# The last tile of each superblock: VectorE turns its gathered rows in 32x32 blocks, in place of TensorE and ScalarE

## The chip, the cores and the metric

The kernel runs on one core of a Trainium2 chip. The metric is the device time of one execution, in microseconds. Its engines run their own instruction streams and meet at semaphores: TensorE (PE; PEld is its weight load), VectorE (DVE), ScalarE (ACT), GpSimd (POOL) and SyncE (SP).

## The reference

A recommendation tower. For each of 2048 samples, 26 tables give one row of 128 numbers each; with the bottom features that makes 27 vectors. All 351 dot products of pairs of them, and the bottom features, go through three dense layers. All is float32.

```python
e = jnp.stack([tbl_0[ids[:, 0]], tbl_1[ids[:, 1]], ..., tbl_25[ids[:, 25]]], axis=1)
all_emb = jnp.concatenate([r_bottom_output[:, None, :], e], axis=1)
gram = jnp.einsum('bfd,bgd->bfg', all_emb, all_emb)
z = gram[:, _TRIU_I, _TRIU_J]
h = jnp.concatenate([z, r_bottom_output], axis=1)
h = jnp.maximum(h @ W_top1 + b_top1, 0.0)
h = jnp.maximum(h @ W_top2 + b_top2, 0.0)
y = h @ W_top3
```

## The kernel before, in words

The batch is cut into 4 superblocks (NSB) of 512 samples, each of 4 tiles (ROWS, numbered r = 0 to 3) of 128 samples. Tiles 0 and 1 are the first half (h = 0), tiles 2 and 3 the second (h = 1).

Most features are gathered: for each tile GpSimd issues one indirect DMA per table (L265), 20 for a tile of the first half and 21 for one of the second, which fetches 128 rows, a row per partition, into `rows[:, r, k + 1, :]`. Feature 0 is the bottom row, which SP loads (L239). GpSimd goes through the tiles in order, and begins tile r of the next superblock when ScalarE has copied its indices (`copy_indices`, L411), which ScalarE does behind its copy of gram unit (r, 0), after TensorE has raised `rows_used[r]` (L535). The remaining tables of a half (6 or 5, "hot") are held in SBUF and are picked with one-hot matrices: VectorE makes these (`make_onehot`, L363), TensorE multiplies (`pick_hot`, L503 and L504) and ScalarE copies the result (L427).

What the pair products need is the transposed form: `embT[d, tile % 2, sample, feature]`, with the 128 numbers of a vector along the partitions. The gathered rows lie with the samples along the partitions. In groups of four features (FGROUPS; six groups a tile: a tile of the second half has five of 4 and one of 2, the first group with the bottom row) TensorE transposes them into PSUM (`transpose_rows`, L517), into one of the two halves of the ring `featP`, and ScalarE copies them to embT (`copy_rows`, L437; for group 0 also to botT, L436). One embT slot serves tiles 0 and 2, the other tiles 1 and 3.

From embT, TensorE makes the pair products of a tile in 8 units of 16 samples (`gram_unit`, L531), in a ring of two banks `gramP`. ScalarE copies all four 32-partition groups of units 0 to 3 of tiles 0 and 2; of all other units ScalarE copies two groups and VectorE the other two (`copy_gram`, L271; `shared`, L319).

Then the tower of a half (`tower`, L176): the products are put in order by transposes (pairs L554, pairsT L563), then hidden1 (L572, L576), hidden2 (L583) and y (L589), with copies by VectorE (L307) and ScalarE.

The order of the work is written out by hand as one list, and each of TensorE, VectorE and ScalarE walks through its part of it in that order. `half(s, h, more)` (L183) is: `matrices(h)`, then the steps of `tower(h)` with the steps of the other half's `start` (its picks, and the transposes of its first tile) put between them. `matrices(h)` (L167) is the 8 gram units of the half's first tile, with the groups of its second tile between them (group u - 1 behind unit u), then the 8 gram units of the second tile. For h = 1 these are gram(2,0), gram(2,1), rows(3,0), gram(2,2), rows(3,1), ... gram(2,6), rows(3,5), gram(2,7), gram(3,0), ... gram(3,7). Ahead of a half VectorE makes the first two one-hot pairs of the next `start` (L389).

At the first unit of a tile, TensorE waits until ScalarE has copied all of the tile's features (L524 to L527):

```python
for side in range(2):
    its = [x for x in FEAT[side::2] if x in HOT_OF[r // 2] or x[:2] == ("rows", r)]
    fb, fk = used(FEAT, s, its[-1])
    pe.wait_ge(feat_free[fb], fk + 2)
```

Of the kernel before, what the change touches and what calls it, by code (L numbers as in the profile page):

```python
# [5 lines left out]
P = 128  # L6
# [21 lines left out]
ROWS = 4  # L28
# [6 lines left out]
UNITS = GPR // GU  # L35
# [11 lines left out]

FGROUPS = [[list(range(f, min(f + 4, 1 + len(g)))) for f in range(0, 1 + len(g), 4)] for g in GATHERED]
MAX_ROWS = 1 + max(len(g) for g in GATHERED)


def w1_rows():
# [11 lines left out]
def dlrm_tower(nc, bottom, ids, hot_ids, tables, w1, b1, w2, b2, w3, out):  # L64
# [7 lines left out]
    with ExitStack() as ctx:  # L72
        def sb(name, shape, dt=F32):
            return ctx.enter_context(nc.sbuf_tensor(name, shape, dt))
# [4 lines left out]
        def sem(name):  # L79
            return ctx.enter_context(nc.semaphore(name))  # L80

        idx_all = sb("idx_all", [P, NSB, ROWS, MAX_ROWS - 1], U32)
        idx_cur = sb("idx_cur", [P, ROWS, MAX_ROWS - 1], U32)
        rows = sb("rows", [P, ROWS, MAX_ROWS, P])
        hot_hi = [sb(f"hot_hi_{n}", [HP, CUT[n], P], F32R) for n in range(NHOT)]
# [4 lines left out]
        embT = sb("embT", [P, 2, P, 32])  # L90
        botT = sb("botT", [P, 2, HALF])
        gram = sb("gram", [P, NJ, 2 * GPR])
# [41 lines left out]
        rows_in = [[sem(f"rows_in_{r}_{g}") for g in range(len(FGROUPS[r // 2]))] for r in range(ROWS)]  # L134
        bottom_in = [sem(f"bottom_in_{r}") for r in range(ROWS)]
        rows_used = [sem(f"rows_used_{r}") for r in range(ROWS)]
        onehot_ready = sem("onehot_ready")
        onehot_used = sem("onehot_used")
        ids_full = [sem(f"ids_full_{b}") for b in range(2)]
# [2 lines left out]
        gram_full = [sem(f"gram_full_{b}") for b in range(2)]  # L142
# [24 lines left out]
        def matrices(h):  # L167

            groups = [("rows", 2 * h + 1, g) for g in range(len(FGROUPS[h]))]
            steps = []  # L170
            for u in range(UNITS):
                steps += [("gram", 2 * h, u)] + groups[u - 1:u] * (u > 0)
            steps += groups[UNITS - 1:]
            return steps + [("gram", 2 * h + 1, u) for u in range(UNITS)]
# [19 lines left out]
        GRAM = [("gram", r, u) for r in range(ROWS) for u in range(UNITS)]  # L194
# [5 lines left out]
        def used(ring, s, item):  # L200

            u = ring.index(item)
            return u % 2, s * len(ring[u % 2::2]) + u // 2

        def hot_at(h, n):

            return h * len(PICKED[0]) + PICKED[h].index(n)
# [104 lines left out]
        def on_vector(step):  # L312


            return step in VECTOR_STEPS

        def shared(r, u):

            return r % 2 == 1 or u >= UNITS // 2  # L319

        @block.vector
        def _(dve):
            nc.vector.memset(embT[:, :, :, NF:32], 0.0).then_inc(consts_ready, 1)
            nc.vector.memset(zrow[:, NSLOT:, :], 0.0).then_inc(consts_ready, 1)
            nc.vector.memset(gram[(Q - 1) * 32:P, :, :], 0.0).then_inc(consts_ready, 1)
            nc.vector.memset(hot_idf[:].bitcast(F32), 0.0).then_inc(idf_zero, 1)
            dve.wait_ge(ident_ready, 1)
            nc.vector.tensor_copy(perm[:], ident[:].rearrange("p (q i) -> p i q", q=Q)).then_inc(consts_ready, 1)
            nc.vector.tensor_copy(identR[:], ident[:]).then_inc(consts_ready, 1)
            dve.wait_ge(hot_ids_in, 16)  # L330
            dve.wait_ge(idf_zero, 1)
            nc.vector.tensor_copy(hot_idf[0:2 * NHOT, :, :].rearrange("p s b -> p (s b)"),
                                  hot_int).then_inc(consts_ready, 1)
            dve.wait_ge(rowid_ready, len(rowid))

            def split(k, n):

                dve.wait_ge(hi_ready, k + 1)
                nc.vector.tensor_tensor(hot_lo[n][:].rearrange("p c d -> p (c d)"), staging[n],  # L339
                                        hot_hi[n][:].bitcast(F32).rearrange("p c d -> p (c d)"),  # L340
                                        ALU.subtract).then_inc(lo_ready, 1)

            def make_onehot(s, h, n, first=False):


                at = PICKED[h].index(n)
                b, k = used(IDS, s, (h, at // 2))
                if at % 2 == 0:
                    dve.wait_ge(ids_full[b], k + 1)
                if at == 0 and not first:  # L350

                    fb, fk = used(FEAT, s, ("hot", 1 - h, NHOT - 1))
                    dve.wait_ge(feat_full[fb], fk + (1 if h == 1 else 1 - len(FEAT[fb::2])))
                m = CUT[n] // PARTS
                for k in range(PARTS):
                    if at >= 2:

                        if k < PARTS - 1:
                            dve.wait_ge(onehot_used, s * NPICKED + (hot_at(h, n - 2) + 1))
                        else:  # L360
                            fb, fk = used(FEAT, s, ("hot", h, n - 2))
                            dve.wait_ge(feat_full[fb], fk + 1)
                    nc.vector.tensor_tensor(  # L363
                        onehot[:, at % 2, k, 0:m, :],
                        idsP[0:HP, b, at % 2, :].unsqueeze(1).to_broadcast([HP, m, HALF]),
                        rowid[CUT[n]][:, k * m:(k + 1) * m].unsqueeze(2).to_broadcast([HP, m, HALF]),
                        ALU.is_equal).then_inc(onehot_ready, 1)

            def run(steps):
                for s, step in steps:  # L370
                    kind, h, n = step
                    if kind == "hot" and n + 2 in PICKED[h]:
                        make_onehot(s, h, n + 2)
                    elif kind == "gram" and shared(h, n):
                        b, k = used(GRAM, s, step)
                        dve.wait_ge(gram_full[b], k + 1)
                        copy_gram(nc.vector, b, h, n, 1).then_inc(gram_free[b], 1)
                    elif kind in ("pairs", "pairsT", "hidden1", "hidden2") and on_vector(step):
                        b, k = used(POST, s, step)
                        dve.wait_ge(post_full[b], k + 1)  # L380
                        if kind == "hidden1" or kind == "hidden2":
                            dve.wait_ge(weights_in, 16 * NWEIGHTS)
                        copy_post(nc.vector, b, *step).then_inc(post_free[b], 1)

            def superblock(s, more):
                for h in range(2):
                    if h == 0 or more:

                        for n in PICKED[1 - h][:2]:  # L389
                            make_onehot(s + h, 1 - h, n)  # L390
                    run(half(s, h, more))

            for b in range(2):
                dve.sem_inc(feat_free[b], 1)
                dve.sem_inc(gram_free[b], 2)
                dve.sem_inc(post_free[b], 1)
            for k, n in enumerate(LOADED):
                if n in PICKED[0]:
                    make_onehot(0, 0, n, first=True)
                split(k, n)  # L400
            with dve.Fori(0, NSB - 1) as s:
                superblock(s, True)
            superblock(NSB - 1, False)
# [70 lines left out]
        def _(pe):  # L474
# [45 lines left out]
            def gram_unit(s, r, u):  # L520
                b, k = used(GRAM, s, ("gram", r, u))
                if u == 0:

                    for side in range(2):  # L524
                        its = [x for x in FEAT[side::2] if x in HOT_OF[r // 2] or x[:2] == ("rows", r)]
                        fb, fk = used(FEAT, s, its[-1])
                        pe.wait_ge(feat_free[fb], fk + 2)  # L527
                pe.wait_ge(gram_free[b], 2 * k + 2)
                for m in range(GU):
                    at = (GU * u + m) * Q  # L530
                    last = nc.tensor.matmul(gramP[0:GRAM_ROWS, b, m * Q * NJ:(m + 1) * Q * NJ],  # L531
                                            embT[:, r % 2, at:at + Q, :].rearrange("p b f -> p (b f)")[:, 0:GRAM_ROWS],
                                            embT[:, r % 2, at:at + Q, 1:NF], start=True, stop=True)
                    if u == m == 0:
                        last.then_inc(rows_used[r], 1)  # L535
                last.then_inc(gram_full[b], 1)
# [120 lines left out]
```

## Time and profile before

| what | value |
|---|---|
| time, median of 2 runs | 450.92 us (450.46 to 451.39) |
| span of the profiled execution, first to last instruction | 448.5 us; 2.4 us less than that median |
| TensorE busy | 381.0 us, 85% |
| VectorE busy | 191.2 us, 43% |
| ScalarE busy | 187.8 us, 42% |
| GpSimd busy | 313.7 us, 70% |
| TensorE's mean granted clock | 0.943 of full |

The span runs from the first to the last instruction of one profiled execution. The time of a run holds a little more, what lies around the span. Register, branch and DMA-issuing instructions do not count as busy, and a busy TensorE is not one at its peak, as its matmuls are pipelined. In a timeline row stand start, duration, engine, line, operation, how many in a row (x), and in brackets the idle time before it and what ended it. A float32 matmul is two records.

### The profile page before, as it was taken

The numbers are of one execution on the slowest core, as the hardware profiler recorded it, in microseconds if no ns is written. First come the engines' busy times: TensorE is split into PE (matmuls) and PEld (weight loads), VectorE is DVE, ScalarE is ACT, GpSimd is POOL, SyncE is SP. The second block draws the span as 40 slices with busy tenths as digits, with TensorE's granted clock in tenths as the row PEclk, the third lists the DMA queues.
The fourth block names the chain that finished last, engine by engine and source line by source line (L and its number), as shares of the span: only waits on it lengthen the run. The fifth ranks groups of instructions, "written<-read, shape, count | busy, mean of one in ns | idle before, by whom it ended". The sixth has DMA issues, their size and how long they took to land.

```text
span 448.5 us, 7790 instructions
## 1 busy us (share of the span) xinstructions
PE 381.0 (85%) x2748; PEld 354.8 (79%) x2748; DVE 191.2 (43%) x357; ACT 187.8 (42%) x663; POOL 313.7 (70%) x336
## 2 busy tenths in 40 slices
PE   1434999995999979995999979995999979996787
PEld 0434899984999879984999879985999879986775
DVE  6552657233571527224472437315373336410221
ACT  1223484345452554335542454426442354426331
POOL 4877777777777777777777777777777777777200
PEclk9976999997999989998899989999799989999799
DMA  5442622222222222222222212212222222222000
GB/s 108 155 158 86 186 73 54 53 60 53 61 54 53 60 58 52 53 52 58 57 54 51 58 52 57 53 51 58 59 53 53 53 53 55 54 53 54 23 1 0
DMA packets 17189, 27.93 MB, mean 62 GB/s; under 512 B 8082, under 2 KB 10650, under 8 KB 17172
## 3 DMA queue, kind: packets, MB, share of 16 engines
q0 software_dynamic: 10496, 21.52, 18.9%
q1 hardware_dynamic: 6676, 6.18, 4.5%
q8 instruction: 11, 0.18, 0.2%
q14 instruction: 6, 0.05, 0.0%
HBM read 27.67 MB, written 0.01 MB: 62 GB/s over the span
## 4 chain that ended last, share of the span: by engine, by line
POOL 68%; issue 23%; PE 5%; DMA 1%; ACT 1%; POOLq 0%; DVE 0%; DVEq 0%
POOL rows L265 68%; PE gramP L531 2%; PE postP L576 1%; DMA idx_all<-ids 1%; PE postP L583 1%; DMA rows<-table,idx_cur 1%; PE postP L572 0%; PE featP L517 0%; PE postP L554 0%; ACT zrow L271 0%; POOLq L72 0%; PE postP L589 0%; PE postP L563 0%; ACT zT L271 0%; ACT idx_cur L411 0%
## 5 line engine op out<-in xcount | busy, mean ns | idle before, releaser
L265 POOL DMA_INDIRECT rows<-table,idx_cur x328 | 312.8, 954 | 103.6 <-issue 99.6
L531 PE MATMUL gramP<-embT 128*122 128x104 f32 x1024 | 129.9, 284 | 0.7
L363 DVE TENSOR_TENSOR onehot<-idsP,rowid 125x1024 fp32r<-125x1024 f32 (+1 forms) x88 | 110.0, 1292 | 47.0 <-PE featP L504 25.7
L531 PEld LDWEIGHTS gramP<-embT 128*122 128x122 f32 x1024 | 125.0, 200 | 4.1 <-ACT gram L271 2.8
L503 PE MATMUL featP<-onehot,hot_hi 125*128 125x256 f32 x376 | 100.7, 304 | 10.1 <-DVE hot_lo L339 7.9
L271 ACT COPY gram<-gramP 32x104 f32<-32x104 f32 x320 | 75.3, 235 | 48.7 <-PE gramP L531 45.7
L504 PE MATMUL featP<-onehot,hot_lo 125*128 125x256 f32 x376 | 95.6, 290 | 0.0
L517 PE MATMUL featP<-ident,rows 128*128 128x128 f32 x344 | 57.4, 289 | 44.0 <-DMA rows<-table,idx_cur 29.8
L271 DVE COPY gram<-gramP 32x104 f32<-32x104 f32 x192 | 51.4, 268 | 94.5 <-PE gramP L531 93.2
L503 PEld LDWEIGHTS featP<-onehot,hot_hi 125*128 125x128 f32 x376 | 74.9, 199 | 11.6 <-issue 9.9
L437 ACT COPY embT<-featP 128x512 f32<-128x512 f32 x96 | 53.0, 557 | 66.6 <-PE featP L517 65.9
L517 PEld LDWEIGHTS featP<-ident,rows 128*128 128x128 f32 x344 | 42.3, 149 | 48.1 <-issue 36.2
L504 PEld LDWEIGHTS featP<-onehot,hot_lo 125*128 125x128 f32 x376 | 74.9, 199 | 0.3
L427 ACT COPY embT<-featP 128x128 f32<-128x128 f32 x88 | 26.6, 409 | 73.0 <-PE featP L504 73.0
L576 PE MATMUL postP<-zT,w_sb 128*128 128x256 f32 x192 | 46.6, 379 | 0.0
L576 PEld LDWEIGHTS postP<-zT,w_sb 128*128 128x128 f32 x192 | 36.4, 190 | 5.0
L307 DVE TENSOR_SCALAR h2T<-postP,b_sb 128x256 f32<-128x256 f32 x16 | 7.0, 479 | 68.2 <-PE postP L583 68.2
L583 PE MATMUL postP<-h1T,w_sb 128*128 128x256 f32 x128 | 29.2, 380 | 0.1
L583 PEld LDWEIGHTS postP<-h1T,w_sb 128*128 128x128 f32 x128 | 23.7, 190 | 3.4 <-ACT h1T L309 0.5
L307 DVE TENSOR_SCALAR h1T<-postP,b_sb 128x256 f32<-128x256 f32 x16 | 7.0, 479 | 33.8 <-PE postP L576 33.8
L572 PE MATMUL postP<-botT,w_sb 128*128 128x256 f32 x64 | 19.2, 381 | 0.2 <-ACT zT L271 0.2
L420 ACT CAST hot_hi<-rows 125x1024 fp32r<-125x1024 f32 (+1 forms) x6 | 6.7, 1116 | 26.9 <-DMA rows<-table 26.9
(32 smaller groups left out, 141.3 us busy)
## 6 DMA issues: line engine op xcount, KB each, us to landing
rows<-table,idx_cur POOLq DMA_INDIRECT x328, 2.5
rows<-table SPq DMA_DIRECT2D x4, 500.0 KB
rows<-table SPq DMA_DIRECT2D x2, 625.0 KB
rows<-bottom SPq DMA_DIRECT2D x16, 64.0 KB, 1.8
w_sb<-w SPq DMA_DIRECT2D x1, 1024.0 KB
w_sb<-w SPq DMA_DIRECT2D x1, 512.0 KB
idx_all<-ids SPq DMA_DIRECT2D x1, 168.0 KB, 3.7
y<-yrow SPq DMA_DIRECT2D x8, 1.0 KB
```

Of the source, the lines that this page charges most:

```text
L265: nc.gpsimd.indirect_dma_start(rows[:, r, k + 1, :], None, tables[t], bass.IndirectOffsetOnAxis(ap=idx_cur[:, r, k:k + 1], axis=0),).then_ ...
L271: return nc.vector.tensor_copy(dst, src) if eng is nc.vector else nc.scalar.copy(dst, src)
L363: nc.vector.tensor_tensor(onehot[:, at % 2, k, 0:m, :], idsP[0:HP, b, at % 2, :].unsqueeze(1).to_broadcast([HP, m, HALF]), rowid[CUT[n]][: ...
L427: last = nc.scalar.copy(embT[:, tile, :, 1 + NCOLD + n], featP[:, b, tile, :])
L437: nc.scalar.copy(embT[:, r % 2, :, feats[0]:feats[-1] + 1], featP[:, b, 0:len(feats), :].rearrange("p f b -> p b f")).then_inc(feat_free[b ...
L503: nc.tensor.matmul(acc, hot_hi[n][:, k * m + c, :], columns, start=first, stop=False)
L504: lo = nc.tensor.matmul(acc, hot_lo[n][:, k * m + c, :], columns, start=False, stop=end)
L517: last = nc.tensor.transpose(featP[:, b, m, :], rows[:, r, f, :], ident[:])
L531: last = nc.tensor.matmul(gramP[0:GRAM_ROWS, b, m * Q * NJ:(m + 1) * Q * NJ], embT[:, r % 2, at:at + Q, :].rearrange("p b f -> p (b f)")[: ...
L572: nc.tensor.matmul(bank, w1_sb[:, 3, col], botT[:, h, :], start=True, stop=False)
L576: last = nc.tensor.matmul(bank, w1_sb[:, part, col], zT[:, part, :], start=False, stop=part == 2)
L583: last = nc.tensor.matmul(postP[:, b, o * HALF:(o + 1) * HALF], w2_sb[:, k, o * P:(o + 1) * P], h1T[:, k, :], start=k == 0, stop=k == H1 / ...
```

## The change

For tile 3 (TURNED) of each superblock only group 0, the bottom row and three gathered features, still goes by TensorE and ScalarE. The other five groups, 18 features, VectorE transposes out of `rows` straight into embT, in blocks of 32x32: one instruction takes 32 samples (partitions), the features of a group and 32 of the 128 numbers. Inside an instruction the samples run fastest on the write side, one element every 32. VectorE does this behind its copy of gram(2,7) and ahead of that of gram(3,0), after a wait for the last unit of tile 1, which read the same embT slot, and for the gathers of each group. TensorE's gram(3,0) waits for all five groups. The ring of `featP` has 30 entries a superblock in place of 35.

```diff
+TURNED = ROWS - 1
...
+        rows_turned = sem("rows_turned")
...
             groups = [("rows", 2 * h + 1, g) for g in range(len(FGROUPS[h]))]
+            if 2 * h + 1 == TURNED:
+                groups = groups[:1]
             steps = []
...
+            def turn_rows(s, g):
+
+                feats = FGROUPS[TURNED // 2][g]
+                f, end = feats[0], feats[-1] + 1
+                dve.wait_ge(rows_in[TURNED][g], (s + 1) * (16 * len(feats)))
+                for b in range(0, P, 32):
+                    for d in range(0, P, 32):
+                        last = nc.vector.transpose(
+                            embT[d:d + 32, TURNED % 2, b:b + 32, f:end].rearrange("p b f -> p f b"),
+                            rows[b:b + 32, TURNED, f:end, d:d + 32])
+                last.then_inc(rows_turned, 1)
+
             def run(steps):
                 for s, step in steps:
                     kind, h, n = step
+                    if step == ("gram", TURNED, 0):
+                        gb, gk = used(GRAM, s, ("gram", TURNED - 2, UNITS - 1))
+                        dve.wait_ge(gram_full[gb], gk + 1)
+                        for g in range(1, len(FGROUPS[TURNED // 2])):
+                            turn_rows(s, g)
...
                 if u == 0:
 
+                    if r == TURNED:
+                        pe.wait_ge(rows_turned, (s + 1) * (len(FGROUPS[r // 2]) - 1))
                     for side in range(2):
```

## Rows read from the trace of the kernel before

**Rows 1.** The page: span, TensorE in 40 slices, its clock, and the chain by engine.

```profile
span 448.5 us, 7790 instructions
...
PE   1434999995999979995999979995999979996787
...
PEclk9976999997999989998899989999799989999799
...
POOL 68%; issue 23%; PE 5%; DMA 1%; ACT 1%; POOLq 0%; DVE 0%; DVEq 0%
```

**Rows 2.** Waits of GpSimd: us in total, times, longest us.

```profile
POOL rows L265 <- issue: 99.6, 327, 0.3
POOL rows L265 <- ACT idx_cur L411: 4.0, 1, 4.0
```

**Rows 3.** The gathers of L265: duration in ns, starts in us; time to landing.

```profile
L265 POOL DMA_INDIRECT rows<-table,idx_cur x328: 940/944/2082, 5.6 to 417.1; - x164
...
DMA to landing us min/median/max: 2.4/2.5/5.4
```

**Rows 4.** Timeline of TensorE, 300 to 325 us: tile 3 of the third superblock.

```profile
301.95 1.85 PE L531 MATMUL gramP<-embT 128*122 128x104 f32 x16
...
309.94 0.65 PE L517 MATMUL featP<-ident,rows 128*128 128x128 f32 x4 [1.91 <-DMA rows<-table,idx_cur]
...
314.98 1.11 PE L517 MATMUL featP<-ident,rows 128*128 128x128 f32 x4 [3.56 <-DMA rows<-table,idx_cur]
...
317.50 0.63 PE L517 MATMUL featP<-ident,rows 128*128 128x128 f32 x2
317.93 7.25 PE L531 MATMUL gramP<-embT 128*122 128x104 f32 x62
```

**Rows 5.** Timeline of TensorE, 255 to 270 us: tile 1 of the same superblock.

```profile
263.72 0.78 PE L517 MATMUL featP<-ident,rows 128*128 128x128 f32 x4 [2.61 <-DMA rows<-table,idx_cur]
```

**Rows 6.** Windows: busy us (instructions) of each engine, granted clock, DMA share, GB/s.

```profile
264.10:267.50 3.40, 3.40 (x19) 3.40 (x18) 0.54 (x2) 1.43 (x4) 2.49 (x4) 0.50 0.18 48
...
311.90:318.70 6.80, 3.72 (x18) 3.72 (x19) 0.65 (x3) 1.48 (x5) 4.97 (x7) 0.50 0.19 48
...
320.00:340.00 20.00, 20.00 (x170) 19.79 (x169) 14.31 (x28) 9.68 (x40) 15.12 (x17) 1.00 0.22 56
340.00:360.00 20.00, 19.76 (x133) 17.59 (x131) 5.87 (x8) 7.10 (x23) 15.12 (x17) 1.00 0.20 53
```

**Rows 7.** Timeline of VectorE, 300 to 325 us.

```profile
302.02 5.68 DVE L363 TENSOR_TENSOR onehot<-idsP,rowid 125x1280 fp32r<-125x1280 f32 x4 [1.65 <-PE idsP L486]
308.07 0.55 DVE L271 COPY gram<-gramP 32x104 f32<-32x104 f32 x2 [0.37 <-PE gramP L531]
...
319.36 0.55 DVE L271 COPY gram<-gramP 32x104 f32<-32x104 f32 x2 [1.06 <-PE gramP L531]
```

**Rows 8.** Timeline of ScalarE, 300 to 321 us: its copy of gram(2,0).

```profile
302.98 0.99 ACT L271 COPY gram<-gramP 32x104 f32<-32x104 f32 x4 [1.06 <-PE gramP L531]
```

**Rows 9.** Groups of VectorE by form: busy us, mean ns, idle us before.

```profile
L363 DVE TENSOR_TENSOR onehot<-idsP,rowid 125x1024 fp32r<-125x1024 f32 x64 | 75.9, 1219 | 26.3 <-PE featP L504 25.7
L363 DVE TENSOR_TENSOR onehot<-idsP,rowid 125x1280 fp32r<-125x1280 f32 x24 | 34.4, 1484 | 20.7 <-PE idsP L486 20.7
...
L271 DVE COPY zrow<-postP 128x64 f32<-128x64 f32 x8 | 1.7, 212 | 0.0
...
L328 DVE COPY perm<-ident 128x128 f32<-128x128 f32 x1 | 0.2, 163 | 0.0
```

**Rows 10.** Timeline of VectorE, 327 to 331 us: four copies to zrow, 40 to 64 elements.

```profile
329.86 0.55 DVE L271 COPY zrow<-postP 128x40 f32<-128x40 f32 x4
```

**Rows 11.** Groups of ScalarE by form: busy us, mean ns, idle us before.

```profile
L437 ACT COPY embT<-featP 128x512 f32<-128x512 f32 x80 | 47.4, 592 | 66.4 <-PE featP L517 65.9
...
L436 ACT COPY botT<-featP 128x128 f32<-128x128 f32 x16 | 4.6, 286 | 1.0 <-PE featP L517 0.8
...
L437 ACT COPY embT<-featP 128x256 f32<-128x256 f32 x8 | 3.1, 383 | 0.1
L437 ACT COPY embT<-featP 128x128 f32<-128x128 f32 x8 | 3.1, 382 | 0.1
```

## The prediction

> **What bounds the kernel now.** I read the chain that ended last first. The reader is to see that GpSimd's gathers at L265 carry 68% of it and that "issue", the short gap behind each gather, carries another 23% [rows 1]. The waits of GpSimd say the same: 327 gaps of 0.3 us, and a single wait on another engine, 4.0 us at the start [rows 2]. So 328 gathers follow one another every 0.95 + 0.30 = 1.25 us, from 5.6 to 417.1 us, each landing about 2.5 us after its issue [rows 3]. A superblock is 82 gathers, so its period is 82 x 1.25 = 102.4 us. Behind the last gather stand some 30 us of work on the last tile.
>
> Next I asked how far TensorE is from becoming the bound, since the row of slices has it near full everywhere but at a few dips [rows 1]. The timeline of TensorE in the third superblock shows what a dip is: it waits 1.91 and 3.56 us for gathers of tile 3 [rows 4], and 2.61 us for those of tile 1 [rows 5]. After each, its granted clock is at the half level (1.2 GHz) for a stretch, 311.9 to 318.7 and 264.1 to 267.5 us. Between the dips it is full: 20.00 and 19.76 of 20 us busy at the full clock [rows 6]. So TensorE has little in hand: per superblock about 8 us of waits and a few us of half clock. A stall of well over 10 us in each superblock makes TensorE, not the gathers, the bound. That is the point on which this prediction turns.
>
> **The change part by part.** All of it happens between gram(2,0) and gram(3,0), which is where I follow the third superblock.
>
> *Removed.* TensorE loses 18 transposes a superblock, ScalarE five copies (four of 128x512 and one of 128x256). Units 2 to 7 of tile 2 no longer stand behind gathers. What that gives: TensorE starts gram(2,0) at 301.95 [rows 4]; ScalarE copies all of units 0 to 3, 0.99 us each, beginning at 302.98 [rows 8], and with group 0 between them (two copies, 0.592 and 0.286 us [rows 11], 0.9 together) it is through unit 3 at 302.98 + 4 x 1.0 + 0.9 = 307.9. Unit 5 needs unit 3's buffer, so units 5, 6 and 7 run from 307.9 to 310.6 at 0.9 us each (two units took 1.85 [rows 4]). VectorE's four one-hots end at 307.7 [rows 7], in time. VectorE copies its half of unit 7 (0.55 us [rows 7]) and is free at about 311.2, that is 9.25 us after gram(2,0) began.
>
> *Added on VectorE.* In program order the turning stands behind the copy of gram(2,7) and ahead of that of gram(3,0), and TensorE's gram(3,0) waits for all of it. So nothing of TensorE's work lies beside it; only gathers not yet landed can hide it, and the last of them lands at 317.5 [rows 4]. It is 16 instructions for each of five groups, 64 of 32 partitions x 128 elements and 16 of 32 x 64: 80 a superblock, 320 in all. The trace shows no such operation. Its nearest rows:
> - The two gram copies that VectorE makes per unit, 32 and 26 partitions x 104 elements, write two different groups of 32 partitions and take 0.55 us together, 0.275 each, one behind the other [rows 7]. An element costs (1484 - 1219) / 256 = 1.04 ns [rows 9]. This makes 0.275 + 24 x 0.00104 = 0.300 us for 128 elements and 0.233 for 64.
> - Lower end: the four copies to zrow (40 to 64 elements, all on the same partitions) take 0.55 us together, though the longest alone is 0.212 [rows 9, 10]: they overlap, one every (0.55 - 0.21) / 3 = 0.113, or 0.06 plus the elements. This makes 0.20 and 0.13 us.
> - Upper end: the turned block is written one 4-byte element every 128 bytes. ScalarE's copies into the same embT show what such writes can cost: 128 single elements take 382 ns, as long as 256 in pairs (383), where 128 side by side take 286 [rows 11]. At two element times each, VectorE would need 0.433 and 0.300 us.
> A gain is excluded, as each instruction moves its elements at some cost and what they replace was already hidden behind gathers.
>
> I take the gram copies, the nearest row: they too are of 32 partitions, change the group of 32 from one to the next, as the inner loop over d does, and stand between waits. So the turning costs 64 x 0.300 + 16 x 0.233 = 22.9 us a superblock.
>
> The single-element writes are where the Trainium skill speaks against this change. "SBUF — State Buffer", Specifications, says that SBUF is read and written in lines of 16 bytes and that every step to a new line pays; ScalarE's 382 against 286 ns agrees. One row of VectorE stands the other way, on the read side: perm<-ident reads 128 elements in 128-byte steps and takes 163 ns [rows 9]. By the row the sum stays; by the rule it is the first rival below. The Trainium skill also has a price for a transpose, 311 ns for 128x128 of a narrower type ("VectorE: DVE Perf Modes", The three transpose paths); no run here shows it, and my estimate by it, with 311 and 244 ns in place of 300 and 233, would be 509 us.
>
> *The stall and what follows.* In the first superblock, gram(3,0) starts 9.25 + 22.9 + 0.2 (a hand-over, my allowance) = 32.35 us after gram(2,0). Before, VectorE's copy of unit 7 began at 319.36 [rows 7], so TensorE went to gram(3,0) at 319.3, 17.35 after. That is 15.0 us later. TensorE's clock will again be at the half level when it resumes; before, the half clock after the wait cost (318.7 - 314.98) / 2 = 1.9 us, all of it ahead of gram(3,0); now it falls behind. So TensorE is 15.0 + 1.9 = 16.9 us late.
>
> By tile 1 of the next superblock it gets back the 2.61 us of wait and the half clock of 3.4 / 2 = 1.7 us there, 4.3 together. At the next tile 3 it comes late with all gathers landed, and pays the same 16.9 again: the 5.5 us of waits there are already in the 17.35. Each further superblock adds 16.9 - 4.3 = 12.6. Sum: 16.9 + 3 x 12.6 = 54.7 us. In general it is 4D - 36.9, where D is the turning of one superblock.
>
> *Who else waits.* Behind TensorE's new wait stand gram(3), the tower of the second half and the next superblock's first picks; behind VectorE's instructions only copies that need gram(3). rows_used[3] comes later by the lateness, and with it SP's bottom load and ScalarE's copy of the indices. GpSimd asks for those of tile 3 only 61 gathers, 76 us, later. The lateness in the third superblock is 16.9 + 2 x 12.6 = 42 us, so the gathers still run unbroken to 417. ScalarE's saving hides behind TensorE.
>
> The profiled span is 448.5 us; the median of the two runs, 450.92, is 2.4 more. So 448.5 + 54.7 + 2.4 = 505.6 us.
>
> **The rivals.**
> 1. *Half-rate writes.* D = 64 x 0.433 + 16 x 0.300 = 32.5 us; late by 26.5, then 22.2 more each time: 93 us, 544 us. For it ScalarE's rows, against it VectorE's strided read. The lateness in the third superblock would be 71 us, just under the 76.
> 2. *Overlapping instructions.* D = 64 x 0.20 + 16 x 0.13 = 14.9 us, so 22.7 in sum: 473.6 us. For it the zrow copies, against it the gram copies, which change partitions as these do.
> 3. *No accumulation.* TensorE's 100% hides room that I don't see, it catches up within a superblock, and only the last one shows: 450.9 + 16.9 = 468 us. Against it the full clock and full slices.
> 4. *Not slower.* VectorE between gram(2,7) and gram(3,0) works at its element rate alone, 1.04 ns each with nothing per instruction: D = 64 x 0.133 + 16 x 0.067 = 9.6 us. TensorE is 3.6 us late, under the 4.3 that it gets back, so only the last superblock pays: 454.5 us. This decides from D below 11.5, or 0.15 us for 128 elements, where 4D - 36.9 passes 9 us. No row of VectorE has so small a fixed part.
>
> **How the numbers follow.** Forecast 0.40, half rate 0.30, overlapping 0.13, no accumulation 0.07, not slower 0.05, and 0.05 for what I have not thought of. About 2% is what a measurement of this kernel can tell from no change. Slower by more than that holds in all cases but the fourth and some of the rest: 0.93; within 2%: 0.06; faster: 0.01, since gathers and the last tile's work would still stand. The range reaches from the one-off stall, 467, past the half rate, 548.
>
> **What would show each step.** The transpose's mean and its count, 320; its sum in a superblock, 23 us; TensorE's wait on VectorE in front of gram(3,0), four times, each some 20 us, where the waits on gathers vanish after the first superblock; the last gather still issued near 417; VectorE's busy time up by 90 us; the chain's end on TensorE and VectorE. The prediction is wrong if the transposes lie under 0.15 us or overlap, if the four stalls do not add up, or if GpSimd begins to wait.

## The result and the profile after

The changed kernel takes 536.21 us (median of 2 runs, 535.76 to 536.67), the kernel before 450.92: a ratio of 1.188, interval 1.183 to 1.194. The profiled execution has a span of 534.8 us, 86.3 more than before. The page of the changed kernel: TensorE and GpSimd in 40 slices, TensorE's granted clock, and the chain that ended last, by engine.

```profile
span 534.8 us, 7844 instructions
...
PE   0609999900699999920499999930399999940287
...
POOL 5877777777777777777777777777777200000000
PEclk9858999965699999975699999985599999985599
...
PE 60%; DVE 22%; ACT 7%; DMA 5%; issue 4%; SPq 2%; DVEq 0%; ACTq 0%
```

GpSimd, 91% of the chain with its gaps before [rows 1], has left it. TensorE has four deep holes where it had shallow dips. What ends them stands in its waits (us in total, times, longest). Before, the first of them was the wait for gathers:

```profile
PE featP L517 <- DMA rows<-table,idx_cur: 29.8, 11, 3.6
```

In the changed kernel that one has gone altogether, and VectorE's transposes stand in its place:

```profile
PE gramP L554 <- DVE embT L380: 123.3, 4, 30.9
PE featP L538 <- ACT embT L448: 14.8, 5, 13.5
PE featP L524 <- DVE hot_lo L343: 7.9, 1, 7.9
```

The gathers themselves have not moved. This is the answer to [rows 3], for the changed kernel; the last begins at 417.5 us, where it was 417.1:

```profile
L269 POOL DMA_INDIRECT rows<-table,idx_cur x328: 940/944/2018, 5.4 to 417.5; - x164
```

The timeline of TensorE in the third superblock, against [rows 4]: gram(2,0) begins at 343.95, units 2 to 7 run through with two short waits for ScalarE, and then comes the hole.

```profile
343.95 1.85 PE L554 MATMUL gramP<-embT 128*122 128x104 f32 x16
345.64 0.60 PE L538 MATMUL featP<-ident,rows 128*128 128x128 f32 x4
346.07 1.05 PE L554 MATMUL gramP<-embT 128*122 128x104 f32 x8
347.28 1.10 PE L554 MATMUL gramP<-embT 128*122 128x104 f32 x8 [0.15 <-ACT gram L275]
348.94 3.86 PE L554 MATMUL gramP<-embT 128*122 128x104 f32 x32 [0.56 <-ACT gram L275]
383.65 6.55 PE L554 MATMUL gramP<-embT 128*122 128x104 f32 x41 [30.85 <-DVE embT L380]
```

VectorE in the same stretch, against [rows 7]: its copy of unit 7, then 80 transposes without a gap, then the wait for gram(3,0).

```profile
352.83 0.55 DVE L275 COPY gram<-gramP 32x104 f32<-32x104 f32 x2 [0.34 <-PE gramP L554]
353.41 30.10 DVE L380 STREAM_TRANSPOSE embT<-rows 32x128 f32<-32x128 f32 x80
385.66 0.55 DVE L275 COPY gram<-gramP 32x104 f32<-32x104 f32 x2 [2.15 <-PE gramP L554]
```

The two forms of the transpose (busy us, mean ns):

```profile
L380 DVE STREAM_TRANSPOSE embT<-rows 32x128 f32<-32x128 f32 x256 | 98.1, 383 | 3.8
...
L380 DVE STREAM_TRANSPOSE embT<-rows 32x64 f32<-32x64 f32 x64 | 17.7, 276 | 0.9
```

And two windows, against [rows 6]: from 4.1 us into the hole to 3.9 us beyond it the granted clock is at the half level (the number ahead of the DMA share); from then to the next hole it is full.

```profile
356.90:387.60 30.70, 3.95 (x19) 3.96 (x20) 26.37 (x76) 0.96 (x5) 23.08 (x26) 0.50 0.19 54
387.60:476.30 88.70, 85.64 (x648) 80.02 (x647) 39.30 (x82) 40.96 (x152) 23.54 (x25) 1.00 0.07 20
```

Where the 86 us came from can be read from the starts of gram(2,0). Before: 97.7, 199.5, 301.9 and 403.8 us; after: 98.4, 221.1, 343.9 and 465.9. TensorE begins gram(2,0) of the last superblock 62.1 us late, 20.5 for each of three superblocks and 0.7 from the start. There it loses 24.2 more: from gram(2,0) to gram(3,0) it takes 39.5 us in place of 17.7, and from there to the end 29.4 in place of 27.0. That is all: 62.1 + 24.2 = 86.3.

### The profile page after: what moved, and what is told of

The parts are those of the page before. It is cut to its first block, busy times and chain, and to the rows that moved or that the text cites. A ratio compares the mean times of both kernels' runs of the same rounds, so it can differ in the third digit from the quotient of the medians.

```text
span 534.8 us, 7844 instructions
## 1 busy us (share of the span) xinstructions
PE 369.6 (69%) x2676; PEld 343.3 (64%) x2676; DVE 307.1 (57%) x677; ACT 177.7 (33%) x643; POOL 314.3 (59%) x336
## 4 chain that ended last, share of the span: by engine, by line
PE 60%; DVE 22%; ACT 7%; DMA 5%; issue 4%; SPq 2%; DVEq 0%; ACTq 0%
DVE embT L380 21%; PE gramP L554 19%; PE featP L524 8%; PE featP L525 8%; PE postP L599 8%; PE postP L606 5%; DMA rows<-table 5%; ACT gram L275 4%; PE featP L538 4%; PE postP L595 3%; PE postP L577 2%; PE postP L612 1%; PE postP L586 1%; SPq L222 1%; PE idsP L507 1%
## 5 line engine op out<-in xcount | busy, mean ns | idle before, releaser
L554 PEld LDWEIGHTS gramP<-embT 128*122 128x122 f32 x1024 | 122.4, 197 | 132.6 <-issue 95.1
L380 DVE STREAM_TRANSPOSE embT<-rows 32x128 f32<-32x128 f32 (+1 forms) x320 | 115.7, 362 | 4.8
L458 ACT COPY embT<-featP 128x512 f32<-128x512 f32 (+2 forms) x76 | 42.2, 560 | 36.9 <-PE featP L538 36.2
L538 PE MATMUL featP<-ident,rows 128*128 128x128 f32 x272 | 42.0, 275 | 14.8 <-ACT embT L448 14.8
L538 PEld LDWEIGHTS featP<-ident,rows 128*128 128x128 f32 x272 | 32.6, 144 | 16.9 <-issue 15.8
```

The lines of the kernel that those rows point to most:

```text
L380: last = nc.vector.transpose(embT[d:d + 32, TURNED % 2, b:b + 32, f:end].rearrange("p b f -> p f b"), rows[b:b + 32, TURNED, f:end, d:d + 32])
L458: nc.scalar.copy(embT[:, r % 2, :, feats[0]:feats[-1] + 1], featP[:, b, 0:len(feats), :].rearrange("p f b -> p b f")).then_inc(feat_free[b ...
L538: last = nc.tensor.transpose(featP[:, b, m, :], rows[:, r, f, :], ident[:])
```

## The experiments

Each alters the changed kernel; the diffs hold the lines that matter. With D for the time of one superblock's turning, the sum of the prediction is 448.5 + 4D - 36.9 for the span. The last, e7_beside, was timed against the kernel before in three rounds; the others ran once, with a profile, and their times are 1.8 us above the spans given here.

**Writing side by side (e1_flat).**

```diff
-                            embT[d:d + 32, TURNED % 2, b:b + 32, f:end].rearrange("p b f -> p f b"),
+                            flat[d:d + 32, f - 4:end - 4, b:b + 32],
```

> Each turned block is written side by side into a scratch tile in place of every 32nd element of embT; the products of tile 3 are then made of what embT held. Changed kernel: a 128-element transpose takes 383 ns and starts every 397, a 64-element one 276 and 290, so 1.67 ns an element, where VectorE's one-hots show 1.04. Theory A, the single-element writes slow it: elements at 1.04 ns, so about 0.30 us and 0.235 us, one every 0.316 and 0.25; D = 24.2 us in place of 30.1, and the span falls by 4 x 5.9 = 24 us, to about 511. Theory B, turning itself runs at 1.67 ns an element wherever it is written: 383 and 276 ns as before, span 535.

Measured: a span of 512.5 us, D = 24.3. VectorE's timeline, third superblock, and the two forms (busy us, mean ns):

```profile
342.99 24.29 DVE L381 STREAM_TRANSPOSE flat<-rows 32x128 f32<-32x128 f32 x80
...
L381 DVE STREAM_TRANSPOSE flat<-rows 32x128 f32<-32x128 f32 x256 | 77.5, 303 | 3.8
...
L381 DVE STREAM_TRANSPOSE flat<-rows 32x64 f32<-32x64 f32 x64 | 15.1, 236 | 1.0
```

An element costs (303 - 236) / 64 = 1.05 ns here and (383 - 276) / 64 = 1.67 ns in embT; the fixed part is the same, 169 ns. Theory A, within 3 ns of what it expected: the steps of 128 bytes on the write side cost 0.6 ns an element, 5.8 us in D. "SBUF — State Buffer", Specifications, of the Trainium skill, which lets each step to a new line of 16 bytes cost something, agrees with 383 against 303 ns.

**One instruction for all 18 features (e2_wide).**

```diff
-                        for g in range(1, len(FGROUPS[TURNED // 2])):
-                            turn_rows(s, g)
+                        turn_rows(s)
```

Here turn_rows waits for all groups of gathers and takes f = 4, end = 22.

> All 18 features in one instruction: 16 of 576 elements a superblock in place of 64 of 128 and 16 of 64, behind all gathers of the tile. Theory A, a fixed part of 0.18 us for each instruction and 1.67 ns an element: 1.14 us each, D = 18.3 us. In the first superblock the turning begins only when the last gather has landed, so TensorE is 18.6 us late there, then 18.3 - 10.3 = 8 more in each of three: span 448.5 + 43 = 491 us. Theory B, the time goes by elements alone (30.1 us for 9216 elements, 3.3 ns each): 1.88 us an instruction, span about 535 or more.

Measured: 495.8 us, 4.8 above what theory A expected. VectorE's timeline, first and second superblock:

```profile
113.66 18.34 DVE L381 STREAM_TRANSPOSE embT<-rows 32x576 f32<-32x576 f32 x16 [5.97 <-DMA rows<-table,idx_cur]
...
225.02 18.33 DVE L381 STREAM_TRANSPOSE embT<-rows 32x576 f32<-32x576 f32 x16
```

D is 18.3 us as theory A has it, and the 6 us of waiting for the last gather show in the first superblock alone, as TensorE is late from then on. So 11.8 of the 30.1 us are the fixed part of the 64 further instructions, some 0.18 us each.

**The same group of 32 partitions four times (e3_same), and the loops swapped (e5_swap).** Both put the loop over d outside; e3_same also reads the group that it writes:

```diff
-                            rows[b:b + 32, TURNED, f:end, d:d + 32])
+                            rows[d:d + 32, TURNED, f:end, b:b + 32])
```

> Four transposes in a row read and write one and the same group of 32 partitions (rows d to d+32 in place of b to b+32, so other numbers are turned). Theory A, transposes wait for the one before because the group of 32 changes: within such a group of four they overlap as the zrow copies do, one every 0.06 us plus its elements, 0.274 and 0.167; with one change in four D = 22.7 us and the span is about 505. Theory B, they stand one behind the other in any case: a start every 0.397 us and a span of 535.

> The two inner loops change places: four transposes in a row write the same group of 32 partitions and read four different ones; the same blocks are turned. Theory A, what holds a transpose back is a change of the group that is written: as in the run where neither changed within four, D = 19.4 us and a span of 492. Theory B, a change of the group that is read holds it back as well: a start every 0.397 us, D = 30.1, span 535.

Measured: e3_same 492.4 us with D = 19.4, e5_swap 536.4 with D = 30.1. VectorE's timeline of e3_same, third superblock:

```profile
331.67 19.41 DVE L380 STREAM_TRANSPOSE embT<-rows 32x128 f32<-32x128 f32 x80
```

and the forms of e5_swap, which are those of the changed kernel:

```profile
L380 DVE STREAM_TRANSPOSE embT<-rows 32x128 f32<-32x128 f32 x256 | 98.1, 383 | 3.8
```

In e3_same the starts of 128-element transposes are 0.255, 0.215, 0.215 and 0.355 us apart, the last at the change of the group: theory A there, with more overlap than I expected (0.274). In e5_swap they are 0.397 apart: theory B there. A transpose waits for the one before if the group of 32 partitions changes on either side, and as a full transpose must change one or the other, no order of the two loops over b and d is free of it. With the loop over the groups of features innermost, five transposes in a row would change neither; no run tried that order. The Trainium skill's rule for this ("VectorE: DVE Perf Modes", Two Vector instructions with no wait between them), that an instruction is held where its input or its output starts in another group than the last, agrees with both runs.

**Both away (e9_flat_same).** The edits of e1_flat and e3_same together.

> Both of VectorE's costs away at once: blocks written side by side into a scratch tile, and four transposes in a row within one group of 32 partitions (other numbers are turned, and tile 3's products are made of what embT held). Theory A, the two are separate costs, elements at 1.04 ns side by side and a pause of about 0.18 us where the group changes: a start every 0.13 to 0.17 us within four, 0.316 at each change, D = 13 to 15 us, span 462 to 470. Theory B, one hides the other (the pause covers slow writes, or the overlap falls away for short instructions): D of 19 us or more, span from 490.

Measured: 483.7 us, D = 16.9, between the theories. VectorE's timeline, third superblock, and the forms:

```profile
328.83 16.93 DVE L381 STREAM_TRANSPOSE flat<-rows 32x128 f32<-32x128 f32 x80
...
L381 DVE STREAM_TRANSPOSE flat<-rows 32x128 f32<-32x128 f32 x256 | 56.6, 271 | 1.2
...
L381 DVE STREAM_TRANSPOSE flat<-rows 32x64 f32<-32x64 f32 x64 | 9.9, 204 | 0.3
```

Within a group of four the starts are 0.193 us apart (0.235 for the first), at a change 0.270. Side by side saves 0.080 us where transposes stand one behind the other and 0.022 where they overlap. So the two savings do not add up: where transposes overlap, most of the slow writes' cost has gone already. Above the elements (128 x 1.05 ns) remain 0.06 us, as much as the prediction had read off the overlapping copies to zrow; what they are, no run tells.

**Only the last superblock (e4_last).**

```diff
-            if 2 * h + 1 == TURNED:
+            if last and 2 * h + 1 == TURNED:
...
-                    if step == ("gram", TURNED, 0):
+                    if step == ("gram", TURNED, 0) and is_last(s):
```

> VectorE turns only in the last superblock; in the first three tile 3 goes by TensorE and ScalarE as before. Theory A, as in the sum: a stall of one superblock makes TensorE D - 6.0 = 24 us late, as it is not late when it comes there; with no others to add to it the span is 448.5 + 24 = 472 us. Theory B, most of the 86 us comes from elsewhere in the loop (other waits, slower gathers, more instructions in the loop's body): the span stays under 460.

Measured: 472.0 us, 23.5 above the kernel before. The timeline of TensorE there:

```profile
407.82 3.86 PE L560 MATMUL gramP<-embT 128*122 128x104 f32 x32 [0.56 <-ACT gram L279]
442.45 3.84 PE L560 MATMUL gramP<-embT 128*122 128x104 f32 x17 [30.77 <-DVE embT L384]
```

Theory A: one stall costs 24 us, and the changed kernel's last superblock loses much the same, 24.2. The other 62 us are the three stalls before it, brought along.

**The turning begun earlier (e6_early), and early and wide (e8_early_wide).** The 80 (or 16) transposes stand ahead of the second half's one-hots, and ScalarE copies all of tile 2's products:

```diff
-            return r % 2 == 1 or u >= UNITS // 2
+            return r % 2 == 1 or (r == 0 and u >= UNITS // 2)
...
+                    if h == TURNED // 2:
...
+                        for g in range(1, len(FGROUPS[TURNED // 2])):
+                            turn_rows(s, g)
```

> The same 80 transposes, but VectorE makes them ahead of the one-hots of the second half, while TensorE goes through gram(2,0) to gram(2,7); ScalarE copies all of tile 2's products so that these don't wait for VectorE. Theory A, the cost is what lies open behind gram(2,7): the turning begins 2 us ahead of gram(2,0) and is over 28 us behind its start, the one-hots then take 5.7 us more before the copy of gram(3,0), so this copy comes 15.5 us later than in the kernel before, in place of 24; 11 us more in each further superblock, span about 495. Theory B, VectorE's time counts wherever it lies: span 535 as in the changed kernel.

> The early place and the 16 wide instructions together, the cheapest form of the change here that turns the right blocks: D = 18.3 us, begun when the last gather has landed or 2 us ahead of gram(2,0), whichever is later. Theory A, only what lies open counts: in the first superblock the turning waits for the last gather, 15.5 us behind gram(2,0), and TensorE falls some 21 us behind; from then on the gathers have landed and each superblock adds 2 us at most, the last none: span about 470, still behind the kernel before since the gathers end when they did. Theory B, each superblock pays its 18.3 us as in the wide run: span 496.

Measured: 505.7 and 477.7 us. TensorE's waits in e6_early:

```profile
PE gramP L554 <- DVE embT L380: 79.3, 4, 20.2
...
PE gramP L554 <- DVE gram L275: 7.7, 3, 2.6
```

and in e8_early_wide:

```profile
PE gramP L554 <- DVE embT L381: 49.8, 4, 25.7
...
PE gramP L554 <- DVE gram L275: 7.8, 3, 2.6
```

Both are on theory A's side: as many transposes, of nearly the same length, cost 29 us less in e6_early than in the changed kernel, and 18 less in e8_early_wide than in e2_wide, because some 10 us of each turning lie beside gram(2,0) to gram(2,7). Both are slower than I expected, by 11 and 8 us. TensorE's timeline of e6_early, third superblock, at gram(3,0):

```profile
359.93 3.62 PE L554 MATMUL gramP<-embT 128*122 128x104 f32 x16 [19.52 <-DVE embT L380]
366.13 7.03 PE L554 MATMUL gramP<-embT 128*122 128x104 f32 x48 [2.58 <-DVE gram L275]
```

The second wait, of gram(3,2) for copies that stand behind the one-hots, was in the expectation: gram(3,2) begins 16.1 us later behind gram(2,0) than in the kernel before, and I had 15.5 for the copy that it waits for. What I had left out is the half clock behind the stall, a term of the prediction's sum: the units from gram(3,2) on take 7.0 us in place of 5.4, and the granted clock is at the half level until 369.5. Over the four superblocks (in the last, where no one-hots stand, from gram(3,0) on) this comes to 8.4 us in e6_early and 9.1 in e8_early_wide, most of the 11 and all of the 8. In e8_early_wide one wait of 25.7 us, in the first superblock, is most of the loss; the three others are 8 us each.

**One group, where VectorE stood idle (e7_beside).**

```diff
+                steps.remove(("rows", TURNED, 1))
...
-                    if step == ("gram", TURNED, 0):
+                    if step == ("gram", TURNED - 1, 6):
...
+                        turn_rows(s, 1)
```

> VectorE turns one group of the five (group 1, whose gathers land first), behind its copy of gram(2,5), where it stood idle for 5.7 us; the other four go by TensorE and ScalarE as before, between the units. Theory A, what the turning costs is what it adds behind the last wait of TensorE: 16 x 0.397 = 6.35 us lie beside the waits for gathers but for 0.6 us, so the time is 450 to 453 us, and no faster, since the gathers end when they did. Theory B, turning on VectorE costs something of its own beside them (slower gathers, held ports): 456 us or more.

Measured: a ratio of 1.0022 to the kernel before, interval 1.0006 to 1.0039 (452.26 against 451.40 us). VectorE's timeline:

```profile
311.44 0.55 DVE L275 COPY gram<-gramP 32x104 f32<-32x104 f32 x2 [2.86 <-PE gramP L553]
312.02 6.37 DVE L380 STREAM_TRANSPOSE embT<-rows 32x128 f32<-32x128 f32 x16
318.42 0.55 DVE L275 COPY gram<-gramP 32x104 f32<-32x104 f32 x2
319.72 0.55 DVE L275 COPY gram<-gramP 32x104 f32<-32x104 f32 x2 [0.75 <-PE gramP L553]
```

Theory A. The copies of units 5 and 6 now close in on the turning from both sides, and the copy of unit 7 comes at 319.72 in place of 319.36 us [rows 7]. In the last superblock the turning begins later behind gram(2,0), and the copies of units 6 and 7 stand together behind it:

```profile
415.63 6.36 DVE L380 STREAM_TRANSPOSE embT<-rows 32x128 f32<-32x128 f32 x16
422.02 1.13 DVE L275 COPY gram<-gramP 32x104 f32<-32x104 f32 x4
```

There gram(3,0) begins at 422.72 us in place of 421.48, 1.2 us late, as much as the spans differ (449.7 and 448.5). So 64 transposes a run cost about 1 us. The gathers pay no price: each takes 944 ns (median) as before, and the last begins at 417.2 us in place of 417.1. But nothing is gained either, as they end when they did. No version here beats the kernel before.

## Why the prediction was right in its course and short in its size

*What bounds the kernel, and who waits.* Right. A stall of over 10 us in each superblock did make TensorE the bound; the waits on gathers vanished, the gathers kept their pace, and GpSimd waited for another engine only at the start, as before.

*The removed part.* Right. VectorE began to turn 353.41 - 343.95 = 9.46 us after gram(2,0), where I had 9.25.

*The cost of one transpose.* This is the step that failed: "I take the gram copies, the nearest row", 0.300 and 0.233 us, D = 22.9. It measured 0.397 and 0.290, D = 30.1. Of the two things in that choice one held: the transposes do stand one behind the other, and written side by side they take 0.316 and 0.250, close to the gram copies. What failed was the rate: I gave the strided write no price, though ScalarE's 382 against 286 ns [rows 11] had shown one, and let VectorE's strided read of 163 ns [rows 9] speak for its writes. The read was no evidence for the write. So 5.8 of the 7.2 us by which D was short are the write steps (e1_flat); the other 1.4 are the gram copies' rate, 0.300 where 0.316 was measured. Rival 1 had the mechanism, with an upper price of 2.08 ns an element; it is 1.67. Its 544 us was nearer than my 505.6.

*The stall and its adding up.* Right. With D = 30.1 the sum gives 4 x 30.1 - 36.9 = 83.5 us; 86.3 were measured. Its pieces: 24.1 for a stall by the sum, 24.2 in the last superblock and 23.5 in e4_last; 19.8 for each further superblock, 20.5 measured. The half clock behind the stall costs 1.9 us in the third superblock, as in the sum: tile 3's eight units take 9.0 us in place of 7.1. The runs with D from 16.9 to 30.1 lie 3 to 5 us above the sum (e2_wide with 6 us for the last gather counted in). So every us of D cost four. The 30.6 us between my forecast and the result are 4 x 7.2 = 28.8 for D and 1.8 of rest.

*The other rivals.* Overlap exists (e3_same) but not in this kernel, whose transposes change the group each time. Where both costs are away (e9_flat_same), rival 2's 0.20 and 0.13 us are what a transpose costs within a group: 0.193 and 0.126. That the stalls do not add up is refuted by the starts of gram(2,0). "Not slower" needed 0.15 us for 128 elements; even with both costs away it is 0.193 and more.

## What to carry to other kernels

Work moved to an engine that is idle half the time is free only where it lies beside a wait; put in line with an engine that was nearly full it makes that engine the bound, and in a loop the stalls add up once they exceed the slack of one turn (here, by the sum, from a D of some 10 us on; the shortest that ran in this place, 16.9, still added up). Before using an operation that the trace does not show, price its write pattern by itself: the same 128 elements took 303 or 383 ns. When many small instructions follow one another, count their fixed part: 16 wide transposes did in 18.3 us what 80 did in 30.1.

## What the runs showed of the hardware that I had not expected

- VectorE's transposes pay for single-element writes 128 bytes apart, 1.67 against 1.05 ns an element, less than double; a copy of VectorE that reads at such steps takes 163 ns for 128 elements, fixed part and all, which is under 1.3 ns an element ([rows 9]).
- Transposes overlap when neither the group of 32 partitions that they read nor the one that they write changes (a start every 0.215 us in place of 0.397), and a change of either ends it.
